# State ring with one spare column, greedy PSUM bank table, delta kept in PSUM, and expert adds ahead of the last two scans

### What is the reference?

```python
def selective_scan(u, delta, A, B, C, D, z, delta_bias):
    delta = softplus(delta + delta_bias[None, :, None])
    dA = exp(einsum('bdl,dn->lbdn', delta, A))
    dBu = einsum('bdl,bnl->lbdn', delta * u, B)
    # per step t: h = dA_t * h + dBu_t;  y_t = sum over n of h * C_t
    return (y + D[:, None] * u) * silu(z)

# block 1: x, z = split(in_proj(layernorm(x0)));  x = silu(causal_conv1d(x));  out = out_proj(y1 - y2)
# block 2: t = rmsnorm(layernorm(x));  combine = softmax of the top 2 of t @ gate_w.T
def body(acc, params):                      # once for each of the 8 experts
    W1, B1, W2, B2, c = params
    h = gelu(tokens @ W1.T + B1)
    return acc + c[:, None] * (h @ W2.T + B2)
```

### What does the change do?

- Ring rows have 513 columns instead of 512. States stand in columns 1 to 512, and GpSimd writes its products one column to the left, in columns 0 to 511, so that the last state stays readable. GpSimd's product no longer waits for the copy to h, and that copy is one instruction for a unit instead of two. It now counts toward the slot's being free.
- The order of uses in the four banks is kept, but the bank of each use is picked by a table: the one expected to be free first.
- Softplus writes delta in its PSUM bank instead of in SBUF, VectorE multiplies u by it from there, and ScalarE copies delta to SBUF in the following unit, behind the copy to h; the bank is free only then.
- In a unit, VectorE adds the expert result and does the delta work between the second and the third scan instead of behind the fourth.
- The addition of the out projection's result to x2 goes in two halves, each one unit behind its product, instead of both in unit 4; its first half moves from unit 4 to unit 3.
- The two comparisons that make the expert masks become one instruction.

Constants follow: 24 linked steps of VectorE per chunk instead of 16, and 32 copies counted per chunk instead of 64. In the diff, "..." marks what is left out.

```diff
+def freed_about(un, name):
+
+    return {"bt": un + 1.3, "out": un + 1.9, "w2": un + 1.7, "b2": un + 2, "x": un + 1.7, "dt": un + 2.2,
+            "lg": un + 1.3}.get(name[0], un + 1.2)
+
+
+def place_loop():
+
+    free = [0.0] * NBANK
+    for _ in range(2):
+        count, place = [0] * NBANK, {}
+        for un in range(UNITS):
+            for name in unit_uses(un):
+                b = min(range(NBANK), key=lambda n: free[n])
+                place[name] = (b, count[b])
+                count[b] += 1
+                free[b] = freed_about(un, name)
+        free = [t - UNITS for t in free]
+    return place, count
+
+
 def mamba_moe_kernel(nc, x_d, win_d, convw_d, convb_d, wx_d, dtw_d, dtb_d, alog_d, dskip_d, wout_d,
                      nw_d, gate_w_d, w1_d, b1_d, w2_d, b2_d, out_d, bc_rows):
     pre_place, pre_count = place_uses(front_uses())
-    loop_place, loop_count = place_uses([n for un in range(UNITS) for n in unit_uses(un)])
+    loop_place, loop_count = place_loop()
     post_place, _ = place_uses(end_uses())
 
     with ExitStack() as ctx:
...
-        ring = sb("ring", [P, RING * NG, T])
+        ring = sb("ring", [P, RING * NG, T + 1])
...
@@ -269,9 +290,7 @@
             def wait_free(self, eng, name, *read):
 
                 b, n = self.place[name]
-                for other in read:
-                    if self.place[other][0] != b:
-                        self.wait_freed(eng, other)
+                self.wait_each_freed(eng, [other for other in read if self.place[other][0] != b])
                 eng.wait_ge(bank_free[b], self.base[b] + n)
 
             def wait_full(self, eng, name):
@@ -284,9 +303,11 @@
 
             def wait_each_freed(self, eng, names):
 
-                last = {self.place[name][0]: name for name in names}
-                for name in last.values():
-                    self.wait_freed(eng, name)
+                for done, n in self.last_freed(names):
+                    eng.wait_ge(done, n)
+
+            def last_freed(self, names):
+                return [self.freed(name) for name in {self.place[name][0]: name for name in names}.values()]
 
             def freed(self, name):
                 b, n = self.place[name]
...
             eng.wait_ge(nsum_done, NSUM0 + UNITS * 2 * c + last + 1)
+            eng.wait_ge(carried, KEPT0 + 1 + UNITS * 2 * c + last + 1)
 
         def slot(un, jj):
             return SLOT[un % (2 * UNITS)] * N4 + jj
+
+        def states(un, jj, n=1):
+
+            return ring[:, slot(un, jj):slot(un, jj) + n, 1:T + 1]
+
+        def products(un, jj, n=1):
+
+            return ring[:, slot(un, jj):slot(un, jj) + n, 0:T]
 
 
...
                     ins = pe.matmul(ybank[D32 * jj:D32 * (jj + 1), :], sel[:, br, :],
-                                    ring[:, slot(pu, jj), :], start=(br == 0 and ng == 0),
+                                    products(pu, jj)[:, 0, :], start=(br == 0 and ng == 0),
                                     stop=(br == BR - 1 and ng == NG - 1))
...
-            def keep_last(cc, pu, half):
+            def delta_act(n, q, br, ph):
+
+                act.wait_ge(du_done, BR * (n + q) + br + 1)
+                ph.free(act.copy(dd[:, br, 0, :], ph.tile(("dt", q, br))[:, :]), ("dt", q, br))
+
+            def keep_last(cc, pu):
 
                 k, un = divmod(pu, UNITS)
-                act.wait_ge(scan_done, SCAN0 + NG * (2 * UNITS * cc + pu) + 2 * (half + 1))
-                s0, first = slot(pu, 2 * half), NG * un + 2 * half
-                act.copy(h[:, k, first:first + 2], ring[:, s0:s0 + 2, T - 1]).then_inc(carried, 1)
+                act.wait_ge(scan_done, SCAN0 + NG * (2 * UNITS * cc + pu + 1))
+                act.copy(h[:, k, NG * un:NG * (un + 1)],
+                         states(pu, 0, NG)[:, :, T - 1]).then_inc(carried, 1)
 
             def decay(c, first, count):
...
-                        decay(nxt, NG * nun + DBANKS - 1, 1)
+                        decay(nxt, NG * nun, DBANKS)
+                        keep_last(cc, pu)
+                        if un - 1 in DT_AT:
+                            q, br = DT_AT[un - 1]
+                            delta_act(NB * (c if q else c + 1), q, br, ph)
                         if un == XLN_AT:
                             xln_act(c + 1)
                         if un == YBAR_AT:
...
 
-            def dt_dve(n, q, br, k, ph):
+            def dt_dve(n, q, br, k, ph, chain):
 
                 delta = dd[:, br, 0, :]
                 dve.wait_ge(sp_ln, BR * (n + q) + br + 1)
-                ins = dve.scalar_tensor_tensor(delta, ph.tile(("dt", q, br))[:, :], 0.0, delta, ALU.max, ALU.add)
-                ph.free(ins, ("dt", q, br))
-                ph.wait_freed(dve, ("dt", q, br))
-                dve.tensor_tensor(dd[:, br, 1, :], delta, u[:, k, q, :], ALU.mult).then_inc(dt_done, 1)
+                v = ph.tile(("dt", q, br))[:, :]
+                chain.link(dve.scalar_tensor_tensor(v, v, 0.0, delta, ALU.max, ALU.add))
+                dve.tensor_tensor(dd[:, br, 1, :], v, u[:, k, q, :], ALU.mult).then_inc(du_done, 1)
 
...
                 brow_tile = ph.tile(("bt", un))[:, :].unsqueeze(1).to_broadcast([P, N4, T])
-                ins = dve.tensor_tensor(ring[:, slot(pu, 0):slot(pu, 0) + N4, :], rep[:, un // UG % 2, :, 1, :],
+                ins = dve.tensor_tensor(states(pu, 0, N4), rep[:, un // UG % 2, :, 1, :],
                                         brow_tile, ALU.mult)
...
+            def out_dve(c, s, ph):
+                dve.wait_ge(xres_in, 16 * (c + 1))
+                ph.wait_full(dve, ("out", s))
+                v = x2[:, 2 * s:2 * s + 2, :].rearrange("p a b -> p (a b)")
+                ph.free(dve.tensor_tensor(v, v, ph.tile(("out", s))[:, :], ALU.add), ("out", s))
+
             def ln2_dve(c, ph, chain):
-                dve.wait_ge(xres_in, 16 * (c + 1))
-                for s in range(2):
-                    ph.wait_full(dve, ("out", s))
-                    v = x2[:, 2 * s:2 * s + 2, :].rearrange("p a b -> p (a b)")
-                    ph.free(dve.tensor_tensor(v, v, ph.tile(("out", s))[:, :], ALU.add), ("out", s))
-                for s in range(2):
-                    ph.wait_freed(dve, ("out", s))
+                ph.wait_each_freed(dve, [("out", s) for s in range(2)])
                 for tb in range(TB):
                     ins = dve.bn_stats(stats2[:, tb, :], x2[:, tb, :])
                 chain.link(ins)
...
                 chain.link(ins)
-                for k in range(2):
-                    ins = dve.tensor_tensor(eq[:, k, :, :], iota[:, :].unsqueeze(1).to_broadcast([P, TB, E]),
-                                            i8[:, :, k].unsqueeze(2).to_broadcast([P, TB, E]), ALU.is_equal)
-                ins.then_inc(top_done, 1)
+                dve.tensor_tensor(eq[:, :, :, :], iota[:, :].unsqueeze(1).unsqueeze(1).to_broadcast([P, 2, TB, E]),
+                                  i8[:, :, 0:2].rearrange("p t k -> p k t").unsqueeze(3).to_broadcast(
+                                      [P, 2, TB, E]), ALU.is_equal).then_inc(top_done, 1)
 
             def b2_dve(p, ph):
...
                         scans(cc, pu, (0, 1), ph)
+                        if un - 1 in OUT_AT:
+                            out_dve(c, OUT_AT.index(un - 1), ph)
                         if un == LN2_AT:
                             ln2_dve(c, ph, chain)
                         if un - 1 in X_AT:
                             conv_dve(c + 1, 1 - k, X_AT.index(un - 1), ph, chain)
-                        scans(cc, pu, (2, 3), ph)
                         f = c if un > FFN_AT else c - 1
                         if un:
                             ffn_dve(f, un - 1, ph, last_ph=loop_phase(c - 1) if un - 1 < UE else None)
                         if un - 1 in DT_AT:
                             q, br = DT_AT[un - 1]
-                            dt_dve(NB * (c if q else c + 1), q, br, k if q else 1 - k, ph)
+                            dt_dve(NB * (c if q else c + 1), q, br, k if q else 1 - k, ph, chain)
+                        scans(cc, pu, (2, 3), ph)
                         if un == LN_AT:
                             ln_dve(c + 1, chain)
                         if un == B2_AT + 1:
...
             chain = Chain(dve, dve_step, pre_steps + NCH * DVE_STEPS)
             gated(NCH - 1, 1, NB - 1, chain)
+            for s in range(2):
+                out_dve(NCH, s, post)
             ln2_dve(NCH, post, chain)
...
-                    pool.wait_ge(carried, KEPT0 + 2 * (2 * UNITS * cc + pu) + half + 1)
-                    s = ring[:, slot(pu, 2 * half):slot(pu, 2 * half) + 2, :]
-                    pool.tensor_tensor(s, s, row, ALU.mult).then_inc(hc_done, 1)
+                    pool.tensor_tensor(products(pu, 2 * half, 2), states(pu, 2 * half, 2), row,
+                                       ALU.mult).then_inc(hc_done, 1)
 
             def tail_pool(p, chain):
 
...
 
-            def spread_group(c, group):
```

(43 more changed lines are left out.)

### What does the profiler show before the change?

How to read it: one execution, slowest core, us unless ns; L and a number is a source line. 1 busy time by engine, 2 the same in 40 slices (tenths; PEclk the granted TensorE clock), 3 DMA queues, 4 the chain that set the end, 5 groups by cost and what they waited for, 6 DMA issues and landing times. The chain is left out here.

```text
span 4926.2 us, 55458 instructions
## 1 busy us (share of the span) xinstructions
PE 3861.6 (78%) x13450; PEld 1892.9 (38%) x13450; DVE 4030.0 (82%) x4160; ACT 3105.2 (63%) x5192; POOL 3719.9 (76%) x1644
## 2 busy tenths in 40 slices
PE   4787877777788777878877887787878878787877
PEld 2334333433434333343433334343333434333344
DVE  5798888979888887988889798888879888897910
ACT  3676666667666666766666676666667666666733
POOL 3697787969778786977879697787868778796810
PEclk7898998989889888989989898898989889898979
DMA  4353353535344353534435353443535344353511
GB/s 129 88 129 97 100 125 91 130 89 127 97 104 121 95 124 88 129 97 108 119 90 129 89 131 93 106 119 94 128 90 129 91 108 119 90 135 90 127 41 51
DMA packets 210633, 521.89 MB, mean 106 GB/s; under 512 B 45914, under 2 KB 73186, under 8 KB 210116
## 3 DMA queue, kind: packets, MB, share of 16 engines
q1 hardware_dynamic: 210244, 517.63, 41.3%
HBM read 235.26 MB, written 11.67 MB: 50 GB/s over the span
## 5 line engine op out<-in xcount | busy, mean ns | idle before, releaser
L1017 POOL TENSOR_TENSOR ring<-ring,BC 128x1024 f32<-128x1024 f32 x1024 | 2437.4, 2402 | 885.1 <-ACT h L632 883.9
L809 DVE TENSOR_TENSOR_SCAN ring<-dA,h,ring 128x512 f32<-128x512 f32 x2048 | 2482.3, 1262 | 444.6 <-ACT dA L645 443.7
L645 ACT ACTIVATE dA<-rep,Asc 128x512 f32<-128x512 f32 x2051 | 1392.0, 685 | 655.9 <-DVE ring L809 630.0
L436 PE MATMUL bank<-tT,w1b 128*128 128x512 f32 x2208 | 1205.2, 695 | 431.0 <-DVE acc L837 243.6
L445 PE MATMUL bank<-w2b,g 128*128 128x256 f32 x4288 | 1098.0, 414 | 220.1 <-ACT g L660 119.4
L1003 POOL TENSOR_TENSOR ring<-rep,BC 128x2048 f32<-128x2048 f32 x257 | 1178.6, 4586 | 54.7 <-DMA rep<-dd 54.7
L445 PEld LDWEIGHTS bank<-w2b,g 128*128 128x128 f32 x4288 | 876.6, 209 | 539.6 <-issue 288.6
L436 PEld LDWEIGHTS bank<-tT,w1b 128*128 128x128 f32 x2208 | 465.5, 222 | 1147.0 <-issue 900.3
L411 PE MATMUL ybank<-ring,sel 128*32 128x512 f32 x4096 | 651.5, 650 | 215.4 <-DVE zs L818 130.2
L655 ACT ACTIVATE g<-bank,b 128x512 f32<-128x512 f32 x536 | 352.4, 678 | 478.6 <-PE bank L436 478.6
L792 DVE TENSOR_TENSOR ring<-rep,bank 128x2048 f32<-128x2048 f32 x257 | 581.8, 2264 | 35.9 <-DMA rep<-dd 19.5
(11 more groups left out here) (116 smaller groups left out, 2323.8 us busy)
## 6 DMA issues: line engine op xcount, KB each, us to landing
rep<-dd SPq DMA_DIRECT2D x2064, 128.0 KB, 2.3
w1b<-in_w SPq DMA_DIRECT2D x138, 512.0 KB, 3.6
w2b<-in_w SPq DMA_DIRECT2D x138, 512.0 KB, 3.5
BC<-bc_rows SPq DMA_DIRECT2D x268, 256.0 KB, 7.4
xln<-in_x SPq DMA_DIRECT2D x18, 512.0 KB, 5.3
out<-acc SPq DMA_DIRECT2D x18, 512.0 KB, 4.2
x<-in_x SPq DMA_DIRECT2D x17, 512.0 KB, 6.1
bc_rows<-dbl SPq DMA_DIRECT2D x17, 128.0 KB, 2.3
```

The source lines that it names most:

```text
L436: ins = pe.matmul(ps[:, :], w1b[:, k, tok(hb)], tT[:, k, :], start=(k == 0), stop=(k == KD - 1))
L645: act.activation(dA[DA_BANK[i]][:, :], rep[:, un // UG % 2, jj, 0, :], ACT.Exp, scale=Asc[:, a:a + 1]).then_inc(dA_done, 1)
L809: dve.tensor_tensor_scan(s, dA[DA_BANK[i]][:, :], s, h[:, k, i:i + 1], ALU.mult, ALU.add).then_inc(scan_done, 1)
L1017: pool.tensor_tensor(s, s, row, ALU.mult).then_inc(hc_done, 1)
```

### How long did it take before?

| | before |
|---|---|
| median of 3 runs | 4928.4 us (4926.19 to 4928.5) |
| profiled execution: its time, its span | 4928.08 us, 4926.2 us |
| VectorE (DVE) busy | 4030.0 us, 82% |
| TensorE (PE) busy | 3861.6 us, 78% |
| GpSimd (POOL) busy | 3719.9 us, 76% |
| ScalarE (ACT) busy | 3105.2 us, 63% |
| granted TensorE clock, mean | 0.889 of full speed |
| DMA, HBM | 41.3% of 16 engines' span, 50 GB/s |

### What did the forecast say?

The prediction took VectorE, busy 82% of the span, to set the pace. From 4928 us it took 210 for shorter VectorE instructions and 90 for waits: 4628, rounded to 4630 us, in a range of 4490 to 4780.

### Faster or slower?

| | before | after |
|---|---|---|
| median, same chip | 4928.45 us (4926.19 to 4929.94, 4 runs) | 4622.52 us (4618.9 to 4626.69, 4 runs) |
| profiled execution: its time, its span | 4928.08 us, 4926.2 us | 4620.44 us, 4618.6 us |
| DVE busy | 4030.0 us | 3776.3 us |
| POOL busy | 3719.9 us | 3482.4 us |
| PE busy | 3861.6 us | 3859.4 us |

What follows compares the result with a forecast made beforehand.

Steps and rivals of the forecast that it cites:

- 210 us for VectorE's shorter instructions: VectorE's delta times u (202 us) and mask comparison (about 41 us) get shorter; of 243 us, 210 counted as saved.
- 90 us for waits: Earlier adds, the convolution's bank wait and VectorE's wait for decays: 90 us saved in all, held less sure.
- the convolution's wait of 148.3 us: Wait in 17 places, once a chunk; looks like a collision in the banks' turns that a table may dissolve.
- TensorE's 243.6 for the adds of the expert results: TensorE's wait in 64 places; adds ahead of the third scan free their bank about 2.5 us earlier.
- VectorE's 443.7 for decays: VectorE's largest idle time, ahead of scans waiting for a decay of ScalarE, which itself waits for scans and TensorE.
- Nothing was counted for GpSimd: GpSimd's 883.9 us of waiting for the copy to h mostly become waiting for scans; it does not end last.
- The strongest way to slower: VectorE meets expert products 2.5 us sooner; 256 add pairs waiting 2 us more: 512 us, about 5200 us; slower 0.07.

### Why the forecast number was right and its reasons in part wrong

The forecast was 4630 us; measured were 4622.52. It summed 210 us for VectorE's shorter instructions and 90 us for waits. The sum came within 8 us, but one term was far too large and the other far too small, so that the number came so close is luck.

- **The main cause.** The largest piece of the 306 us that the runs isolate, about half, is that TensorE no longer waits in program order for a PSUM bank: with only the bank table and the earlier addition to x2 put into the old kernel it took 4768.53 us in place of 4928.06, 160 us less. In the old kernel the w2 products of unit 4 waited 6.29 us in every chunk for the addition to x2, and a wait of 7.1 us ahead of a scan followed in unit 5; in unit 14 another product waited 3.26 us for the b2 bank. With the two parts, units 4 and 5 became 4.1 us shorter a chunk and unit 14 became 4.8 us shorter, of 9.6 in all 32 units.
- **For the other half either of two groups of parts gives most or all.** On top of the bank table and the earlier addition, the ring part (row pitch of 513, GpSimd not waiting for the copy) gave 109 us more, 269 in all; order, delta in PSUM and one mask comparison in its place gave 160 more, 320 in all; both together gave the 306 of the change. The kernel after without the ring part took 4607.86 us, so that part adds nothing in the end.
- **The term that was too large: nearly all of the 243 us of shorter VectorE instructions lies on the path, counted as 210.** The busy time fell about as foreseen, by 253.7 us. But with delta and masks put back, all else as in the new kernel, the time was 4636.31 us, 14 us more, with intervals that overlap. Two things were not seen. The product's 2.2 us were not a property of the instruction: in 128 of 130 cases it ended 544 to 553 ns behind the GpSimd instruction that it had started beside, so its length hung on where it began in that instruction. With both inputs still in SBUF it took 1664 ns when only the order in the unit was changed in the old kernel, and 1283 ns in the new kernel with delta and masks put back. And in the new kernel VectorE had idle time to give: with delta and masks back its busy time rose by 107.8 us and its idle time fell by 82.6, of which 65.5 ahead of scans (330.4 to 264.9 us). The step fits the old kernel better: with ring rows of 513 columns alone VectorE's busy time fell by 76 us, its idle time stayed (896.2 and 894.4 us), and the time fell by 79 us. What this part is worth hangs on what else is fixed.
- **The term that was too small: 90 us for all waits.** It was based on the convolution's wait of 148.3 us, TensorE's 243.6 for the adds of the expert results, and VectorE's 443.7 for decays. That a bank table shortens the convolution's wait was right: it is 87.5 us now (163.2 with the banks back in turn). But two parts that shorten bank waits gave 160 us in the old kernel. The earlier addition to x2, whose wait of 100.7 us stood in the trace, was not in the sum at all. Behind that wait the granted TensorE clock was lower, and the 16 products there took 5.1 to 6.8 us in place of 3.7. The adds' wait, which was in the sum, gave nothing by itself: moving the adds and the delta work ahead of the third scan in the old kernel took it from 243.6 to 82.1 us, and the time stayed at 4927.85 us.
- **Nothing was counted for GpSimd.** That was right for its wait for the copy: with the copy awaited and the products in place again the time was 4606.75 us, not more. The row pitch was not seen: 513 columns alone, in the old kernel, gave 79 us, with GpSimd's product down from 2361 to 2179 ns in the median and VectorE's product with it, from 2228 to 1711 ns in the mean. In the new kernel it gave nothing: with GpSimd's products in place behind the copy it took 4607.86 us with 512 columns and 4606.75 with 513.
- **The strongest way to slower did not come.** It had VectorE meet the expert products too early and wait 512 us more. VectorE's wait for them is 194.5 us, 207.6 before. With the order alone in the old kernel it rose to 257.0 us, and a wait of 185.9 us for the logarithm came beside it, while TensorE's busy time rose by 76 us at a granted clock of 0.877 in place of 0.889: no gain in all. So the order pays only where the other waits are gone; putting the adds behind the fourth scan in the new kernel costs 66 us, the most of the four parts that were undone alone.

What stays open: how the 160 us divide between the table and the earlier addition, as they were not run apart, and what the earlier addition is worth in the new kernel, where it was never taken out. A chunk is cut into units of four scans; taking the table out of the new kernel cost 31 us and left units 4 and 5 as they were (7.98 and 9.23 us), which speaks for the earlier addition there and for the table in unit 14 (22.02 in place of 15.98 us). That is 6 us in each of 16 chunks, so other units, 9 to 11 and 22 among them, won back most of it. How much of the order's missing gain in the old kernel is due to the lower clock is open too.

### What carries over to other kernels?

Where engines wait for one another in a ring, undo parts in groups as well as singly: here four single undoings gave back 95 of 306 us, while combinations showed that either of two groups of parts can bring most of the second half. Look for waits that come once per loop, in order of time, at the in-order engine that feeds the rest; the time between two fixed points (here every fourth scan) shows in which stage they cost. Read the products behind a long wait of TensorE too: here they were slower as well as late. And before counting a too long instruction as a saving, see whether it is long of itself or waits beside another engine, and whether its engine has idle time that would take up the saving.

### What was unexpected of the hardware?

- The row pitch of a tile in SBUF changed GpSimd's product of two rows of 512 with a third: 2361 ns in the median at 512 columns (in place), 2177 to 2182 ns at 513, in place or shifted by one column, and 2362 ns again when 512 was put back. GpSimd's product that reads another tile and writes four rows of this one did not change (4537 and 4532 ns in the median). Why was not tested.
- In the old kernel VectorE's product of two SBUF inputs ended 544 to 553 ns behind GpSimd's running instruction in all of 128 cases, and took 692 and 693 ns in the two where GpSimd ran nothing at its start. With one input in PSUM, in the new kernel, it took 691 to 693 ns all 130 times, 96 of them begun beside a running GpSimd instruction.
- Of GpSimd's 1024 products in the old kernel 96 took over 2450 ns, up to 2844, and each of these ran beside a product or mask comparison of VectorE with two SBUF inputs. In the new kernel none took over 2242 ns.
- In the old kernel TensorE's 16 products behind each wait of 6.3 us took 5.1 to 6.8 us at a mean granted clock of 0.54 to 0.72; with the wait gone they took 3.72 us.
